# Rounding expert weights: two comparisons on VectorE and a subtraction on TensorE, in place of a rounding by a large constant on ScalarE and a clamp

## The diff under test

For each matrix, VectorE compares the weights times their scale with 0.5 (step 5) and with -0.5 (step 6); each gives 0 or 1 in bf16. TensorE multiplies the first by the identity and the second by the negated identity into the same part of a bank, so that the transposes are subtracted: eight matmuls of 128x128 with fp32 sums, in place of four bf16 transposes. Both ScalarE operations and the clamp go. The copy from the bank now reads 512 fp32 values per partition. The next matrix's load is released by the second comparison in step 6. The negated identity is made once, at the start.

```diff
@@ sync
-                    sp.wait_ge(w_mul, e * U + i * U * E)
+                    sp.wait_ge(w_q, e * U + i * U * E)
@@ scalar
-            def round_weights(v, s, w):
-
-                n = v(w * U + U)
-                if s == 4:
-                    act.wait_ge(w_inv, n)
-                    a.activation(wqt[:], wraw[:], ACT.Identity, bias=wlim[:, 0:1], scale=wsi[:]).then_inc(w_mul, U)
-                else:
-                    act.wait_ge(w_mul, n)
-                    a.activation(wqt[:], wqt[:], ACT.Identity, bias=wlim[:, 1:2]).then_inc(w_int, U)
...
                         act.wait_ge(w_tr, v(w * U + U))
                         a.copy(wT[:, bass.ds(i + w, 1)].rearrange("p o k d -> p (o k) d"),
-                               bP[:, 0:256].bitcast(BF16).rearrange("p (k d) -> p k d", k=KC)).then_inc(w_cp, U)
+                               bP[:].rearrange("p (k d) -> p k d", k=KC)).then_inc(w_cp, U)
...
-                    if w is not None and s in (4, 5):
-                        round_weights(v, s, w)
@@ vector
             v.tensor_copy(identb[:], C["ident"]).then_inc(whp_rdy, 1)
+            TS(nidentb[:], C["ident"], -1.0, None, ALU.mult).then_inc(whp_rdy, 1)
...
-                if s == 6:
-                    dve.wait_ge(w_int, n)
-                    TS(wqb[:].rearrange("p c h -> p (c h)"), wqt[:], 1.0, -1.0, ALU.min, ALU.max).then_inc(w_q, U)
+                if s in (5, 6):
+
+                    dve.wait_ge(w_inv, n)
+                    TS(wqb[:, s - 5].rearrange("p c h -> p (c h)"), wraw[:], wsi[:], (0.5, -0.5)[s - 5], ALU.mult,
+                       (ALU.is_gt, ALU.is_lt)[s - 5]).then_inc(w_q, U // 2)
@@ tensor
                 if s == U - 1:
                     pe.wait_ge(w_q, n)
                     pe.wait_ge(rot_rdy, v(0))
-                    bank = bP[:, 0:256].bitcast(BF16)
                     for k in range(KC):
                         for r in range(KC):
-                            last = nc.tensor.transpose(bank[:, k * D + r * P:k * D + r * P + P],
-                                                       wqb[:, r, k * P:(k + 1) * P], identb[:])
+                            for x, sign in enumerate((identb, nidentb)):
+                                last = mm(bP[:, k * D + r * P:k * D + r * P + P], wqb[:, x, r, k * P:(k + 1) * P],
+                                          sign[:], start=(x == 0), stop=(x == 1))
                     last.then_inc(w_tr, U)
```

More of the change, by code:

```diff
@@ L107, in adaln_attn_ffn @@
         identb = sb("identb", [P, P], BF16)
+        nidentb = sb("nidentb", [P, P], BF16)
         maskb = sb("maskb", [P, T], BF16)
@@ L210, in adaln_attn_ffn @@
         wraw = view(ar_att, KC * TOK, [KC * D])
-        wqt = view(ar_att, KC * TOK + 512, [KC * D])
         wjunk = view(ar_att, KC * TOK + 1024, [KC * D])
-        wqb = view(ar_att, KC * TOK + 1536, [KC, D], BF16)
+        wqb = view(ar_att, KC * TOK + 1536, [2, KC, D], BF16)
         wabs = sb("wabs", [P, 1])
@@ L218, in adaln_attn_ffn @@
         wmean = sb("wmean", [P, 1])
-        wlim = sb("wlim", [P, 2])
         wT = sb("wT", [P, 3 * E, KC, D], BF16)
@@ L251, in adaln_attn_ffn @@
         tr2_mm, tr2_cp = sem("tr2_mm"), sem("tr2_cp")
-        w_abs, w_sum, w_mean, w_inv, w_mul, w_int, w_q, w_tr, w_cp = (
-            sem(n) for n in ("w_abs", "w_sum", "w_mean", "w_inv", "w_mul", "w_int", "w_q", "w_tr", "w_cp"))
+        w_abs, w_sum, w_mean, w_inv, w_q, w_tr, w_cp = (
+            sem(n) for n in ("w_abs", "w_sum", "w_mean", "w_inv", "w_q", "w_tr", "w_cp"))
         w_sc = sem("w_sc")
@@ L422, in _ @@
             g.memset(zeros[:], 0.0).then_inc(init, 1)
-            for k, limit in enumerate((MAGIC, -MAGIC)):
-                g.memset(wlim[:, k:k + 1], limit).then_inc(init, 1)
             g.memset(kT[:], 0.0).then_inc(init, 1)
@@ L431, in _ @@
             g.memset(gtab[:, T:], 0.0).then_inc(init, 1)
-            pool.wait_ge(init, 14)
+            pool.wait_ge(init, 12)
             g.memset(d0z[:, :, 0:1], 0.0).then_inc(init, 1)
@@ L584, in _ @@
             act.reg_load(half_inv, RINV[0:1, :].bitcast(U32))
-            act.wait_ge(init, 16)
+            act.wait_ge(init, 14)
             inv = act.alloc_register("inv")
@@ L807, in _ @@
             v.tensor_copy(bt[:, :, :, 2], bn32[:]).then_inc(whp_rdy, 1)
-            dve.wait_ge(init, 16)
+            dve.wait_ge(init, 14)
             hl = h32[:, 1, :, 2].rearrange("p (k b) -> p k b", k=KC)
@@ L1190, in late_transposes @@
                     last.then_inc(tr2_mm, 1)
-            pe.wait_ge(whp_rdy, KC + 7)
-            pe.wait_ge(init, 16)
+            pe.wait_ge(whp_rdy, KC + 8)
+            pe.wait_ge(init, 14)
             for bank in (bR, bZ):
```

## The program it belongs to

```python
def _weight_quant(w):
    s = 1.0 / jnp.clip(jnp.mean(jnp.abs(w)), EPS, None)
    return jnp.clip(jnp.round(w * s), -1.0, 1.0) / s

def bitlinear(x, w):
    wq = w + jax.lax.stop_gradient(_weight_quant(w) - w)
    xq = x + jax.lax.stop_gradient(_act_quant(x) - x)
    return xq @ wq.T

for e in range(E):
    g = bitlinear(xf, wg[e])
    u = bitlinear(xf, wu[e])
    y = bitlinear(jnp.square(jax.nn.relu(g)) * u, wd[e])
    out = out + jnp.where((idx == e)[:, None], y, 0.0)
```

## Baseline

| | |
|---|---|
| time, three runs | 850.67, 850.9 and 854.31 us, median 850.9 us |
| profiled execution | 853.61 us, span 851.6 us |
| PE busy | 747.9 us (88%), 12926 instructions |
| DVE busy | 685.5 us (80%), 3700 |
| ACT busy | 463.7 us (54%), 1792 |
| POOL busy | 278.2 us (33%), 692 |
| chain that ended last | PE 38%, DVE 37%, issue 11%, ACT 10% |

### Profiler output for the unedited kernel

How to read it: one execution, slowest core, us unless ns; L and a number is a source line. 1 busy time by engine, 2 the same in 40 slices (tenths; PEclk the granted TensorE clock), 3 DMA queues, 4 the chain that set the end, 5 groups by cost and what they waited for, 6 DMA issues and landing times.

```text
span 851.6 us, 38036 instructions
## 1 busy us (share of the span) xinstructions
PE 747.9 (88%) x12926; PEld 648.3 (76%) x12926; DVE 685.5 (80%) x3700; ACT 463.7 (54%) x1792; POOL 278.2 (33%) x692
## 2 busy tenths in 40 slices
PE   4366999999999999999999999999999999637986
PEld 2134899988999999888888888888899988425344
DVE  3845788888888888888888888888888886847795
ACT  2445366666666666666666666666555555315411
POOL 2330333343343334433333333333333332013430
PEclk9777599999999999999999999999999999765899
DMA  7100000000000000000000000000000000000000
GB/s 251 28 1 2 3 15 12 12 12 12 25 12 12 12 12 12 12 23 5 16 12 12 12 12 12 12 12 0 3 0 0 0 0 2 0 0 1 1 20 31
DMA packets 13185, 13.54 MB, mean 16 GB/s; under 512 B 2300, under 2 KB 12376, under 8 KB 13144
## 3 DMA queue, kind: packets, MB, share of 16 engines
q1 hardware_dynamic: 13144, 13.01, 4.9%
HBM read 11.96 MB, written 1.05 MB: 15 GB/s over the span
## 4 chain that ended last, share of the span: by engine, by line
PE 38%; DVE 37%; issue 11%; ACT 10%; DVEq 1%; DMA 1%; SPq 1%; POOL 0%; ACTq 0%; POOLq 0%
PE bank_R L1266 4%; DVE nsum L860 4%; PE bank_A L1317 4%; DVE hp L860 3%; PE bank_M L1304 3%; PE bank_P L1290 3%; ACT d0n L593 3%; PE bank_Z L1248 3%; DVE Cm L927 3%; DVE d0h L876 3%; PE bank_N L1276 2%; DVE h L860 2%; PE bank_S L1304 2%; DVE hp L888 2%; DVE nmx L914 2%
## 5 line engine op out<-in xcount | busy, mean ns | idle before, releaser
L500 POOL TENSOR_TENSOR qb<-qT,cf 128x128 f32<-128x128 f32 x256 | 119.9, 474 | 136.3 <-DVE hp L888 78.6
L1317 PE MATMUL bank_A<-Cm,pr 128*128 128x64 f32 x768 | 128.6, 276 | 0.3 <-ACT As L614 0.3
L1317 PEld LDWEIGHTS bank_A<-Cm,pr 128*128 128x128 f32 x768 | 106.3, 192 | 17.8 <-DVE Cm L927 1.7
L614 ACT COPY As<-bank_A 128x192 f32<-128x192 f32 (+1 forms) x256 | 87.6, 342 | 31.8 <-PE bank_A L1320 30.5
L860 DVE TENSOR_TENSOR_SCAN nsum<-d0n,bank_N 128x48 f32<-128x48 f32 x256 | 64.4, 252 | 35.8 <-ACT d0n L593 30.2
L1248 PE MATMUL bank_Z<-hp,whp 128*128 128x32 f16 x2048 | 93.0, 184 | 0.0
L1329 PE MATMUL bank_O<-As 128*128 128x64 f32 x512 | 92.3, 262 | 0.4 <-DVE om L932 0.2
L1266 PE MATMUL bank_R<-hp,whp 128*128 128x32 f16 x2192 | 84.6, 182 | 8.3 <-DVE hp L888 5.8
L1276 PE MATMUL bank_N<-hp,whp 128*128 128x16 f16 x2048 | 89.4, 173 | 0.0
L1329 PEld LDWEIGHTS bank_O<-As 128*128 128x128 f32 x512 | 78.4, 193 | 0.7 <-issue 0.7
L1266 PEld LDWEIGHTS bank_R<-hp,whp 128*128 128x128 f16 x2192 | 68.6, 96 | 12.8 <-DVE hp L888 9.2
(11 more groups left out here) (348 smaller groups left out, 2161.1 us busy)
## 6 DMA issues: line engine op xcount, KB each, us to landing
ar_att<-in_L_ffn_wg SPq DMA_DIRECT2D x8, 256.0 KB, 2.6
ar_att<-in_L_ffn_wu SPq DMA_DIRECT2D x8, 256.0 KB, 2.6
ar_att<-in_L_ffn_wd SPq DMA_DIRECT2D x8, 256.0 KB, 2.6
xtb<-in_x SPq DMA_DIRECT2D x4, 256.0 KB, 5.3
out<-ar_v SPq DMA_DIRECT2D x32, 32.0 KB, 1.8
ar_whh<-in_L_cond_W_hh SPq DMA_DIRECT2D x1, 768.0 KB, 4.5
ar_wih<-in_L_cond_W_ih SPq DMA_DIRECT2D x1, 768.0 KB, 7.4
cf<-in_consts SPq DMA_DIRECT2D x1, 571.0 KB, 5.2
```

What stands on the lines that cost most here:

```text
L500: g.tensor_tensor(qb[:, n % 4], qT[:, h, :, b].unsqueeze(1).broadcast_to([P, SM, U]), C["qmask"].unsqueeze(2).broadcast_to([P, SM, U]), AL ...
L614: a.copy(As[:, p, 0:w], bA[:, 0:w]).then_inc(at_cp, 1)
L1317: mm(bA[:, c * 64:(c + 1) * 64], pr[:, n % 2, c * P:(c + 1) * P], Cm[:, n % 2], start=True, stop=True)
```

## Timing with the edit

The kernel now needs 0.51% more time.

The changed kernel took 857.31 us (median of 7 runs, 855.73 to 858.88); the kernel before 853.07 us (median of 7, 850.67 to 856.74). The ratio is 1.0051, with a 95% interval from 1.0028 to 1.0075: slower, by about half a per cent. The forecast was 848.8 us, counted down from 850.9 us, the median of the three runs known then; counted from 853.07 us the same change would give 851.0 us. So 2.2 us of the distance belong to the base, and 6.3 us to the change.

A forecast was written before the change was run, and what follows sets the result against it. TensorE, held up by ScalarE, was taken to bound the first half, VectorE's order up to the reset sum the second; 850.9 - 4.2 + 2.1 = 848.8 us, between 844 and 856.

The forecast's parts named there:

- first half (15): ScalarE's operations gone: First half: scaling ahead of the reset gate's tanh idles TensorE 0.35 us, the second operation delays 0.15 us; 0.50 us gained.
- first half: TensorE's four more matmuls: First half, TensorE nearly always busy: eight matmuls in place of four transposes add an estimated 0.22 us, with little slack.
- first half: the first comparison: First half: the added comparison mostly fits into VectorE's slack, since TensorE ends those steps.
- second half (9): ScalarE's operations gone: Second half: ScalarE's absence returns an estimated 0.10 us per matrix.
- second half: the first comparison: Second half, a step before the clamp, in the same place of VectorE's order: charged about 0.33 us, as the clamp.
- second half: TensorE's four more matmuls: Second half: TensorE's extra matmuls find slack before the next state.
- second half: the second comparison, longer than the clamp: A comparison was assumed to cost what the clamp costs, 0.42 us; a per-partition scalar does not by itself slow it.
- The strongest way to the other side: Comparisons of about 0.65 us each delay steps 0.23 us more, 24 x 2 times: 860 us; slower by over 0.5% had 0.21.
- The later load of the next matrix: The weight load starts about two steps later but has three steps left, so no wait was in sight.

## Looking back

### Why the prediction was wrong: the added comparison raced GpSimd in the second half, and had too little slack in the first

The main cause of the slower time is the first of the two comparisons. Leaving it alone out of the changed kernel brought the time from 857.31 to 849.71 us. In the second half it takes 5.1 us (197.08 to 191.97 us over nine matrices), and 2.8 us of that is a race with GpSimd: with the comparison one instruction earlier, all else the same, that stretch took 194.26 us, and the whole kernel 853.56 us, beside 854.06 us for the kernel before.

How the race runs: VectorE's subtraction that makes the low part of the new state releases GpSimd's multiplication `qb`, and in the second half `qb` starts 0.32 us behind it, in step 5 as in step 6. The second comparison, in step 6, starts 0.16 us behind the subtraction, as the clamp did in the kernel before. The first comparison, in step 5, has one more instruction ahead of it, the reciprocal of one column, and starts 0.29 us behind. So it meets `qb` to within 0.03 us. There `qb` went first, and the comparison lasted 0.78 us; with the comparison one instruction earlier, 0.15 us ahead of `qb`, it lasted 0.47 us and `qb` grew from 0.46 to 0.65 us. Where `qb` was well ahead, as in the first half with the comparison put behind the row maximum, the comparison ended 0.28 us after `qb` did, the same distance as in the changed kernel (0.28 to 0.29 us). In all three the durations fit one of the two working while the other waits. In step 5 of the changed kernel's first half `qb` starts later, 0.42 us behind the subtraction, when GpSimd's copies of the values are nearly done; the comparison is then 0.11 us ahead and goes first.

The page "SBUF — State Buffer" of the Trainium skill, section "Who interferes with whom", says that a `tensor_scalar` of VectorE which uses two port pairs contends with GpSimd, and that whoever issues first has the shared pair for its whole instruction while the other fully blocks. Which ports the comparison used no run here shows; the waiting agrees, with 0.28 to 0.29 us from the end of `qb` to the end of the comparison, in both places. One thing the measurement puts more finely: in the changed kernel the comparison's start stands 0.03 us ahead of `qb`'s in the profile and it still lost, while a clamp added at that place of the kernel before, 0.06 us ahead, lasted its usual 0.41 us. So the start shown is not the moment that decides.

The meeting of the two was to be seen in the trace of the kernel before: there `qb` lasted 0.58 us beside the clamp of step 6, and 0.46 us at the median of all its executions.

```profile
423.94 0.17 DVE L888 TENSOR_TENSOR hp<-h,hp 128x8 f16<-128x8 f32 x1
...
424.26 0.58 POOL L500 TENSOR_TENSOR qb<-qT,cf 128x128 f32<-128x128 f32 x1 [1.88 <-PE bank_N L1226]
```

Point by point, what was forecast against what the runs measured for one matrix. The first half goes by its typical iteration, the median of 15, because iteration 2 of some traces begins at the low clock; the second half by the mean of its nine.

| term | forecast | measured | by which run |
|---|---|---|---|
| first half (15): ScalarE's operations gone | -0.50 us | -0.53 us | kernel before without them |
| first half: TensorE's four more matmuls | +0.22 us | +0.20 us | changed kernel without them |
| first half: the first comparison | 0 (slack) | +0.20 us | changed kernel without it |
| second half (9): ScalarE's operations gone | -0.10 us | -0.03 us | kernel before without them |
| second half: the first comparison | +0.33 us | +0.57 us, 0.31 of it the race | changed kernel without it, and with it one instruction earlier |
| second half: TensorE's four more matmuls | 0 (slack) | 0 | changed kernel without them |
| second half: the second comparison, longer than the clamp | 0 | +0.06 us | step 6, 2.82 to 2.88 us |

- That ScalarE held up TensorE in the first half was right: TensorE's idle time for that tanh fell from 30.7 to 16.3 us over the whole kernel. It was read from one line, an idle of 0.35 us ahead of the gate's matmuls.
- That the four more matmuls cost about 0.2 us in the first half and nothing in the second was right.
- The step that failed first was the price of the first comparison in the second half. It was taken from the clamp, which holds VectorE for 0.33 us, and step 5 was called the same place as the clamp's in step 6. It is not: the reciprocal ahead of it puts the comparison 0.13 us later, level with `qb`, where the clamp was clearly ahead. Of 0.57 us, 0.31 us is that, and 0.26 us is the ordinary price.
- The second step that failed was the slack of VectorE in the first half. It was said that the comparison would mostly fit, since TensorE ends those steps. In step 5 that does not hold: in the kernel before, too, VectorE has no idle time there between the subtraction for the new state and the next scan. The comparison held the next instruction back by 0.39 us, and the step grew from 2.05 to 2.23 us, that is by less. What gave some of it back is inside one duration: without the comparison the multiplication `Cm` lasted 0.37 us and ended 0.08 us behind the end of `qb`; with it, 0.22 us. The same step without the first comparison, and then in the changed kernel:

```profile
230.47 0.18 DVE L874 TENSOR_TENSOR hp<-h,hp 128x8 f16<-128x8 f32 x1
...
230.89 0.46 POOL L497 TENSOR_TENSOR qb<-qT,cf 128x128 f32<-128x128 f32 x1
...
231.07 0.37 DVE L913 TENSOR_TENSOR Cm<-selL,rl 128x64 f32<-128x64 f32 x1
231.36 0.19 DVE L846 TENSOR_TENSOR_SCAN zsum<-d0z,bank_Z 128x24 f32<-128x24 f32 x1
```

```profile
230.79 0.47 DVE L944 TENSOR_SCALAR ar_att<-ar_att,wsi 128x512 bf16<-128x512 f32 x1
230.90 0.68 POOL L497 TENSOR_TENSOR qb<-qT,cf 128x128 f32<-128x128 f32 x1
...
231.44 0.22 DVE L913 TENSOR_TENSOR Cm<-selL,rl 128x64 f32<-128x64 f32 x1
231.58 0.19 DVE L846 TENSOR_TENSOR_SCAN zsum<-d0z,bank_Z 128x24 f32<-128x24 f32 x1
```

- A second clamp added at that place of the kernel before cost 0.16 us in the typical iteration. An engine that does not end most steps in the base need not have 0.4 us to spare in this one.
- A comparison takes 0.48 us where the clamp took 0.42 us. The forecast put them equal, although the row it quoted for an operation with a per-partition scalar said 0.48 us. That is the 0.06 us of step 6.
- The strongest way to the other side was drawn as comparisons of about 0.65 us everywhere, 860 us. The direction was that; but the median was 0.48 us, and only eight of 48 were long.
- The later load of the next matrix was no wait, as forecast: without the first comparison, with the load still released in step 6, the kernel took 849.71 us.

The sum closes for the two stages: forecast 15 x -0.28 = -4.2 us and 9 x +0.23 = +2.1 us. In the first half the three terms give -0.53 + 0.20 + 0.20 = -0.13 us, and the typical iteration fell by 0.12 us, 1.8 us over 15; the whole half fell by 2.4 us, the rest of it in three iterations that differ from the typical one, iteration 2 among them. In the second half 9 x (-0.03 + 0.57 + 0.06) = +5.4 us against +5.4 us. The medians of the whole time differ by 4.2 us, the two stages by 3.0 us; the rest lies outside them, where the profiles scatter by some microseconds, and its cause stays open.

### What to carry to other kernels

When work is put on VectorE beside a GpSimd instruction, read both engines' timelines at that place and ask what releases each: two instructions that follow the same one at nearly the same distance meet nearly every time (eight of nine here), and 0.1 us of order can be worth 0.3 us per meeting. The price of an operation is read from a row with the same neighbours, not only the same shape. And slack is tested by what an added operation of that length costs: VectorE had no idle time in the step where 0.39 us were added, and yet a part of it was free, because one of its instructions had been waiting inside its own duration.

### What the runs showed of the hardware that was not expected

- A collision between VectorE and GpSimd appears in no idle column. It lies inside the duration of the one that waits: 0.78 us in place of 0.47 on VectorE, or 0.65 to 0.67 us in place of 0.46 on GpSimd. A wide spread in the durations of one line (465/480/785 ns above) is the sign of it.
- Where the comparison lost, it ended 0.28 to 0.29 us behind the end of what GpSimd had been doing, whether that was `qb` or one of the short copies of 128x32. So a copy did not lengthen it while it ended 0.15 to 0.18 us behind the comparison's start (0.47 us), and did where it ended 0.23 us behind (0.51 us) or 0.27 us behind (0.55 us, once).
- The order was settled a little after the start that the profile shows: a GpSimd instruction that began up to 0.04 us behind the comparison or the clamp went first, and one that began 0.055 us or more behind waited; the runs have none in between. A copy of 128x32 that lost took 0.41 to 0.52 us in place of 0.24.
- Copying 512 fp32 sums from a bank to bf16 on ScalarE took 0.586 us at the median, exactly as long as copying 512 bf16 values did, so the change of type in the bank was free there.
